# Masked expert inputs: seven and one plain input instead of eight

### What is the reference?

```python
logits = jnp.einsum('bsh,eh->bse', hidden_states, router_w) + router_b
routing_weights = jax.nn.softmax(logits, axis=-1)
_, top_k_indices = jax.lax.top_k(routing_weights, TOP_K)      # TOP_K = 2
mask = jax.nn.one_hot(top_k_indices, E, dtype=hidden_states.dtype).sum(axis=-2)   # E = 8
out = jnp.einsum('bse,ehd,bsd->bsh', mask, expert_w, hidden_states)
out = out + jnp.einsum('bse,eh->bsh', mask, expert_b)
...
h = _layernorm(x, axis=-1) * (1 + cb) + sb
x = x + gb * _L0_ffn_ref(h, ...)
```

### What was edited?

The mask of the last expert is no longer applied. Because a token's masks add up to two, the sum over e of m_e W_e h equals 2 W_7 h plus the sum over the first seven of m_e (W_e - W_7) h. GpSimd takes W_7 from the other seven weights and doubles it, once, in place, behind the third unit's `rstd1`. The masked inputs, the mask rows in DRAM, the spread masks and the selectors have seven experts each. The eighth product of TensorE takes `h2T` as it is and opens the accumulation; the bias product comes second, and the waits for `a_mk` and `v_hm` stand behind the plain product.

```diff
--- before.py
+++ after.py
@@ -18,6 +18,7 @@
 H, D = 8, 16
 S, HALF = 33, 16
 E = 8
+EM = E - 1
 EPS = 1e-5
 NP = 3
 NW = H * S
@@ -116,7 +117,7 @@
         rb = sb("rb", [P, E])
         ebr = sb("ebr", [NP * E, C]); ebs = sb("ebs", [NP * E, NP, C], BF16)
         ebt = sb("ebt", [NP * E, 2, C], BF16); ebp = sb("ebp", [NP * E, C], BF16)
-        sel = sb("sel", [NP * E, E, P], BF16)
+        sel = sb("sel", [NP * E, EM, P], BF16)
         warm = sb("warm", [P, 512], BF16)
         cT = sb("cT", [P, B]); scT = sb("scT", [P, B])
         wmod = sb("wmod", [P, 6 * C])
@@ -153,11 +154,11 @@
         lg = sb("lg", [P, BT, E]); top = sb("top", [P, BT, E]); topi = sb("topi", [P, BT, E], mybir.dt.uint32)
         hit = sb("hit", [P, BT, 2, NP * E], BF16); ident16 = sb("ident16", [P, P], BF16);
         mkT = sb("mkT", [NP * E, BT * P], BF16); mkL = sb("mkL", [NP * E, L], BF16)
-        mkb = [sb(f"mkb{i}", [P, E, BT * P], BF16) for i in range(2)]
-        hm = [sb(f"hm{i}", [P, E, L]) for i in range(2)]
+        mkb = [sb(f"mkb{i}", [P, EM, BT * P], BF16) for i in range(2)]
+        hm = [sb(f"hm{i}", [P, EM, L]) for i in range(2)]
         moeT = sb("moeT", [P, BT * P])
 
-        scratch = nc.dram_tensor("mask_rows", (2, E, BT * P), BF16, kind="Internal").ap()
+        scratch = nc.dram_tensor("mask_rows", (2, EM, BT * P), BF16, kind="Internal").ap()
 
         pT = [bank("pT0"), bank("pT1")]
         pR = [bank("pR0"), bank("pR1")]
@@ -178,7 +179,7 @@
         a_sum1 = sem("a_sum1"); a_mu1 = sem("a_mu1"); a_sq1 = sem("a_sq1"); g_ve1 = sem("g_ve1"); g_rs1 = sem("g_rs1"); a_xn1 = sem("a_xn1")
         v_bs2 = sem("v_bs2"); v_mv2 = sem("v_mv2"); v_ve2 = sem("v_ve2")
         a_mu2 = sem("a_mu2"); a_sq2 = sem("a_sq2"); g_ve2 = sem("g_ve2"); g_rs2 = sem("g_rs2"); a_xn2 = sem("a_xn2")
-        g_nm1 = sem("g_nm1"); g_nm2 = sem("g_nm2")
+        g_we = sem("g_we"); g_nm1 = sem("g_nm1"); g_nm2 = sem("g_nm2")
         t_xT = sem("t_xT"); a_hT = sem("a_hT"); t_hb = sem("t_hb"); a_hs = sem("a_hs")
         t_row = sem("t_row"); a_row = sem("a_row"); a_th = sem("a_th")
         v_sum = sem("v_sum"); v_f = sem("v_f"); v_fp = sem("v_fp"); v_inv = sem("v_inv"); v_lin = sem("v_lin"); a_u = sem("a_u"); a_uR = sem("a_uR")
@@ -284,11 +285,11 @@
                 sp.wait_ge(a_mk, n + 1)
                 if n >= 2:
                     sp.wait_ge(d_mkb[n % 2], 16 * (n // 2))
-                sp.dma_start(scratch[n % 2][:, 0:w], mkT[0:E, 0:w]).then_inc(d_mk, 16)
+                sp.dma_start(scratch[n % 2][:, 0:w], mkT[0:EM, 0:w]).then_inc(d_mk, 16)
                 sp.wait_ge(d_mk, 16 * (n + 1))
                 if n >= 2:
                     sp.wait_ge(v_hm, before(n - 1))
-                sp.dma_start(mkb[n % 2][:, :, 0:w], spread(scratch[n % 2][:, 0:w], [P, E, w], 0)).then_inc(d_mkb[n % 2], 16)
+                sp.dma_start(mkb[n % 2][:, :, 0:w], spread(scratch[n % 2][:, 0:w], [P, EM, w], 0)).then_inc(d_mkb[n % 2], 16)
 
             def store(n):
                 sp.wait_ge(v_out, n + 1)
@@ -339,9 +340,20 @@
                     pool.wait_ge(v_ve2, n - LATE + 1)
                 rstd(n, ve2, rs2, g_rs2, mu2, nm2, g_nm2)
 
+            def expert_weights():
+
+
+                pool.wait_ge(d_late, 32)
+                nc.gpsimd.tensor_tensor(weT[:, 0:EM, :], weT[:, 0:EM, :], spread(weT[:, EM, :], [P, EM, C], 1),
+                                        ALU.subtract).then_inc(g_we, 1)
+                pool.wait_ge(g_we, 1)
+                nc.gpsimd.tensor_scalar(weT[:, EM, :], weT[:, EM, :], 2.0, None, ALU.mult).then_inc(g_we, 1)
+
             for i in range(-2, NU + 2):
                 run(i, -1, rstd2)
                 run(i, 2, rstd1)
+                if i == 0:
+                    expert_weights()
 
         @block.scalar
         def _(act):
@@ -648,7 +660,7 @@
                 on_partitions(ebs, ebt, ebp[:, :], pmask, v_ebp)
 
             def selectors():
-                nc.vector.tensor_copy(sel[:, :, :], spread(ident[0:NP * E, 0:E], [NP * E, E, P], 2)).then_inc(v_ebp, 1)
+                nc.vector.tensor_copy(sel[:, :, :], spread(ident[0:NP * E, 0:EM], [NP * E, EM, P], 2)).then_inc(v_ebp, 1)
 
             def modulation(part):
 
@@ -885,14 +897,15 @@
                 if n >= LATE:
                     for k in quarters:
                         dve.wait_ge(t_mb, 4 * late_image(n, b) + k + 1)
-                        nc.vector.tensor_tensor(hm[b][:, 2 * k:2 * k + 2, :],
-                                                four_banks(k)[:, :].rearrange("p (e l) -> p e l", e=2),
-                                                spread(own, [P, 2, L], 1), ALU.mult).then_inc(v_hm, 1)
+                        ne = min(2, EM - 2 * k)
+                        nc.vector.tensor_tensor(hm[b][:, 2 * k:2 * k + ne, :],
+                                                four_banks(k)[:, 0:ne * L].rearrange("p (e l) -> p e l", e=ne),
+                                                spread(own, [P, ne, L], 1), ALU.mult).then_inc(v_hm, 1)
                     return
                 if b == 0:
                     dve.wait_ge(d_mkb[n % 2], 16 * (n // 2 + 1))
                 nc.vector.tensor_tensor(hm[b][:, :, :], mkb[n % 2][:, :, b * L:(b + 1) * L],
-                                        spread(own, [P, E, L], 1), ALU.mult).then_inc(v_hm, 1)
+                                        spread(own, [P, EM, L], 1), ALU.mult).then_inc(v_hm, 1)
 
             def total(n):
                 dve.wait_ge(t_out, n + 1)
@@ -1114,37 +1127,41 @@
                 for k in range(4):
                     if q > 0:
                         pe.wait_ge(v_hm, masked_before(before(n) + b - 1) + k + 1)
-                    for a in range(2):
+                    for a in range(min(2, EM - 2 * k)):
                         ins = mm(four_banks(k)[:, a * L:(a + 1) * L], sel[:, 2 * k + a, :], mkT_of(n)[:, b * L:(b + 1) * L],
                                  start=True, stop=True)
                     ins.then_inc(t_mb, 1)
 
-            def back_experts(n, b, own=range(E)):
+            def back_experts(n, b, own=range(EM)):
                 img = before(n) + b
                 dst = moe_bank(n)[:, b * L:(b + 1) * L]
                 if own[0] == 0:
-                    back_biases(n, b, dst)
+                    back_plain(n, b, dst)
                 for e in own:
                     if n >= LATE and e % 2 == 0:
                         pe.wait_ge(v_hm, masked_before(img) + e // 2 + 1)
-                    ins = mm(dst, weT[:, e, :], hm[b][:, e, :], start=False, stop=(e == E - 1))
-                if own[-1] == E - 1:
+                    ins = mm(dst, weT[:, e, :], hm[b][:, e, :], start=False, stop=(e == EM - 1))
+                if own[-1] == EM - 1:
                     ins.then_inc(t_moe, 1)
 
-            def back_biases(n, b, dst):
-                if n < LATE:
-                    pe.wait_ge(v_hm, before(n) + b + 1)
+            def back_plain(n, b, dst):
+
                 if b == 0:
-                    pe.wait_ge(a_mk, n + 1)
                     if n == 0:
                         pe.wait_ge(v_ebp, 8)
+                        pe.wait_ge(g_we, 2)
                     if n == LATE:
                         pe.wait_ge(v_x2, NU)
                     elif n == LAST:
                         pe.wait_ge(v_out, LATE)
                     elif n > 0:
                         pe.wait_ge(v_out, n)
-                mm(dst, ebp[:, :], mkT_of(n)[:, b * L:(b + 1) * L], start=True, stop=False)
+                mm(dst, weT[:, EM, :], h2T_of(n)[:, b * L:(b + 1) * L], start=True, stop=False)
+                if b == 0:
+                    pe.wait_ge(a_mk, n + 1)
+                mm(dst, ebp[:, :], mkT_of(n)[:, b * L:(b + 1) * L], start=False, stop=False)
+                if n < LATE:
+                    pe.wait_ge(v_hm, before(n) + b + 1)
 
             def back_out(n):
                 pe.wait_ge(a_moe, before(n + 1))
@@ -1207,7 +1224,7 @@
             mid_y(LAST)
             back_logits(LATE)
             mid_gate(LAST)
-            back_experts(LATE - 1, 1, range(4, E))
+            back_experts(LATE - 1, 1, range(4, EM))
             back_mk(LATE)
             back_mb(LATE, 0)
             back_out(LATE - 1)
@@ -1216,15 +1233,15 @@
             back_experts(LATE, 0, range(4, 6))
             back_logits(LAST)
             back_mb(LATE, 1)
-            back_experts(LATE, 0, range(6, E))
+            back_experts(LATE, 0, range(6, EM))
             back_experts(LATE, 1, range(0, 3))
             back_mk(LAST)
             back_experts(LATE, 1, range(3, 6))
             back_mb(LAST, 0)
-            back_experts(LATE, 1, range(6, E))
+            back_experts(LATE, 1, range(6, EM))
             back_experts(LAST, 0, range(0, 4))
             back_out(LATE)
-            back_experts(LAST, 0, range(4, E))
+            back_experts(LAST, 0, range(4, EM))
             back_out(LAST)
 
 
```

### What does the profiler show before the change?

The page is one execution under the profiler, slowest core; times in us unless marked ns, Lnnn a source line. Parts: engine busy times, 40 slices in busy tenths (PEclk is TensorE's granted clock), DMA queues, the critical chain, the costliest instruction groups (busy, mean ns, idle before and its releaser), DMA issues.

```text
span 294.3 us, 5456 instructions
## 1 busy us (share of the span) xinstructions
PE 264.9 (90%) x1876; PEld 183.4 (62%) x1876; DVE 269.1 (91%) x561; ACT 228.7 (78%) x641; POOL 59.4 (20%) x59
## 2 busy tenths in 40 slices
PE   8999887999798899989999999899999889799995
PEld 3444643975486487737675667647774668476664
DVE  7999999998979999999999999999999999982671
ACT  4885898699897998799879988998879667655310
POOL 4204401800452023402070027002200300000100
PEclk9999998699999999999999999999999999999999
DMA  6640000020004000330015000600050004200101
GB/s 177 198 122 0 0 0 0 2 74 2 0 2 161 2 1 0 68 115 0 2 21 161 0 0 3 183 0 1 2 164 17 1 1 104 78 2 0 36 2 53
DMA packets 12011, 12.93 MB, mean 44 GB/s; under 512 B 1021, under 2 KB 10960, under 8 KB 11216
## 3 DMA queue, kind: packets, MB, share of 16 engines
q1 hardware_dynamic: 11540, 12.19, 14.2%
q10 hardware_dynamic: 444, 0.40, 0.5%
HBM read 10.44 MB, written 2.15 MB: 43 GB/s over the span
## 4 chain that ended last, share of the span: by engine, by line
DVE 53%; issue 15%; PE 15%; ACT 14%; POOL 2%; ACTq 0%; DVEq 0%; POOLq 0%
DVE AT L827 19%; DVE T L791 13%; DVE hm L894 4%; ACT A L496 3%; PE pY L1130 3%; ACT xn L396 2%; ACT c L479 2%; PE pT L1045 2%; DVE x L846 2%; PE pE L1130 2%; DVE mask L762 1%; PE pR L1045 1%; PE pL L1096 1%; DVE prodF L804 1%; ACT T L432 1%
## 5 line engine op out<-in xcount | busy, mean ns | idle before, releaser
L791 DVE COPY_PREDICATED T<-mask,T 128x672 f32<-128x672 int16 (+11 forms) x54 | 83.0, 1538 | 0.5
L827 DVE TENSOR_TENSOR AT<-T,c 128x2064 f32<-128x2064 f32 x32 | 72.3, 2303 | 0.0
L1130 PE MATMUL pE<-hm,late 128*128 128x256 f32 x224 | 52.6, 386 | 0.0
L496 ACT ACTIVATE A<-pT 128x512 f32<-128x512 f32 x64 | 35.1, 602 | 18.1 <-PE pT L1045 17.8
L1130 PEld LDWEIGHTS pE<-hm,late 128*128 128x128 f32 x224 | 41.2, 190 | 6.6
L312 POOL TENSOR_SCALAR ve<-sq 128x4 f32<-128x4 f32 (+1 forms) x14 | 8.8, 630 | 167.9 <-ACT xn L362 167.9
L1045 PE MATMUL pT<-first,AT 128*128 128x128 f32 x256 | 35.9, 286 | 6.2 <-DVE AT L837 6.1
L1045 PEld LDWEIGHTS pT<-first,AT 128*128 128x128 f32 x256 | 29.5, 146 | 13.9 <-DVE AT L837 13.0
L496 ACT ACTIVATE A<-pR 128x512 f32<-128x512 f32 x64 | 35.4, 618 | 0.5 <-PE pR L1045 0.5
L396 ACT ACTIVATE xn<-x,nm,rs 128x128 f32<-128x128 f32 x64 | 26.5, 485 | 10.5 <-POOL nm L320 10.5
L1045 PE MATMUL pR<-first,AT 128*128 128x128 f32 x256 | 34.4, 279 | 0.0
(11 more groups left out here) (145 smaller groups left out, 394.8 us busy)
## 6 DMA issues: line engine op xcount, KB each, us to landing
mkb<-mask_rows SPq DMA_DIRECT2D x6, 1024.0 KB, 5.4
x<-in_x SPq DMA_DIRECT2D x7, 256.0 KB, 5.8
out<-x SPq DMA_DIRECT2D x7, 256.0 KB, 5.7
late<-in_late SPq DMA_DIRECT2D x1, 592.0 KB, 3.8
mkb<-mask_rows SPq DMA_DIRECT2D x1, 512.0 KB, 3.7
x<-in_x SPq DMA_DIRECT2D x2, 128.0 KB, 3.5
wmod<-in_wmod ACTq DMA_DIRECT2D x1, 256.0 KB, 3.7
out<-x SPq DMA_DIRECT2D x2, 128.0 KB, 3.3
```

Source lines behind the costliest of these rows:

```text
L496: nc.scalar.activation(A[b][:, m, 2 * j:2 * j + 2, :].rearrange("p h l -> p (h l)"), four_banks(k)[:, :], ACT.Copy).then_inc(a_A, 1)
L791: nc.vector.copy_predicated(rows[:, :, :, j0:j1], spread(mask[:, k, 0:w, j0:j1], [P, w, H, j1 - j0], 2), rows[:, :, :, j0 + (1 << bit):j1 ...
L827: nc.vector.tensor_tensor(AT[:, bt, :, :].rearrange("p h (j r) -> p h j r", r=BLK), spread(T[n % 2][:, bt, 0:H, 0:NB], [P, H, NB, BLK], 3) ...
L1130: ins = mm(dst, weT[:, e, :], hm[b][:, e, :], start=False, stop=(e == E - 1))
```

### How fast was the old version?

| | |
|---|---|
| time, median of 3 runs | 295.96 us (295.38 to 296.02) |
| the profiled execution: its own time | 296.11 us |
| its span | 294.3 us |
| mean granted TensorE clock | 0.988 |
| TensorE matmul busy | 264.9 us (90%), 1876 instructions |
| VectorE busy | 269.1 us (91%) |
| ScalarE busy | 228.7 us (78%) |
| GpSimd busy | 59.4 us (20%) |
| chain that ended last | DVE 53%, issue 15%, PE 15%, ACT 14%, POOL 2% |
| `hm` from `mkb` and `h2T` | 13 operations, 29.6 us on VectorE |
| load of `mkb` | 1024 KB a unit, 5.4 us to landing |

### Faster or slower?

Slower: a run takes 0.65% more time than it did.

The changed kernel takes 297.4 us (median of 10 runs, 296.12 to 298.48) against 295.35 us for the kernel before (10 runs, 295.16 to 296.02): ratio 1.0065, 95% interval 1.0048 to 1.0082. It is 0.65% slower.

The account below looks back on a forecast made before the run. The prediction took VectorE to set the time between about 60 and 262 us and TensorE at the end. It summed 295.96 - 3.7 - 0.65 + 1.0 = 292.6 us, range 291.2 to 294.8.

Parts of the forecast that it names:

- 13 shorter products give 3.7 us: VectorE's 13 long masked products, cut from 2048 to 1792 elements, save 0.28 us each, 3.7 us in all.
- TensorE and ScalarE keep 2 to 3 us of slack: Between about 60 and 262 us, TensorE (29.65 us busy of 32) and ScalarE (28.93) keep some 2 to 3 us.
- The two engines take turns; VectorE may lose up to 2 us once; I count 1.0: Near 33 us, two added GpSimd operations may hold VectorE up to 2 us once; 1.0 us is counted as loss.
- 0.65 us fall off the end of the chain: At the end, TensorE's selector products go from eight to seven for each of three images, saving an estimated 0.65 us.
- The named way to slower: GpSimd holds VectorE 3 us or more, TensorE's clock falls for longer, TensorE takes over: about 297.5 us; slower at all 0.05.
- the predicted fall of the clock: A shifted start makes TensorE's granted clock fall for longer than in the one stretch already at 0.50; about 297.5 us.

### Why was the prediction wrong?

The forecast was 292.6 us, 1.1% faster; measured were 297.4 us, 0.65% slower.

**The main cause.** The shorter masked products let VectorE reach a pair of 2.3 us products, each with both operands in SBUF (the products `AT`; the second pair of each two-image unit), 0.34 us after GpSimd had begun the power for a layer norm two units on, instead of 1.11 us after. VectorE had come to the router's logits 0.9 us after they were ready; now it was there 0.17 us early, and the pair follows from there. In the traces every such power that began 0.33 to 0.38 us ahead of the pair was held (nine of nine), and of those that began 0.64 to 2 us ahead none was. Here GpSimd was held to the pair's end: the power took 6.00 us instead of 1.01, ScalarE's normalisation of that unit began 6.53 us behind the pair's start instead of 4.97, and the loop back to the next pair, over the attention, the experts and the routing, took 32.24 us a unit where the kernel before takes 31.55. TensorE, which waited for nothing there before, waited 1.31 us for the late normalisation. With the short masked products as the only change the time stayed at 295.62 us, against 295.49, with the same held power; with the changed kernel's squares for that layer norm moved ahead of the scaling of the experts' output on ScalarE, the power took 1.01 us, the units 31.04 us and the kernel 293.77 us (ratio 0.9924). That one swap is worth 1.4% (1.0065 - 0.9924), twice the loss, and it brings most of the forecast gain but not all: 293.77 us against 292.6.

Point by point:

- **"13 shorter products give 3.7 us."** This is the step that failed. The size of one was right (2014 ns from 2280, so 0.27 us each, 3.5 us in all). That all of it counts was read from VectorE being busy 31.76 of 32 us. That share told who sets the time now, not how far off the next loop was, nor that this loop depends on when VectorE's pair starts. Up to the third two-image unit the gain came in (its second pair at 116.25 us against 116.43 in spite of a start 1.3 us late); each of the next three units cost 0.6 to 0.7 us more than before.
- **"TensorE and ScalarE keep 2 to 3 us of slack."** Wrong as a reading of busy shares. Their busy times have slack, and their chain has not: it waits 3.00 us for GpSimd's product where it waited 1.62. In the steady units 5 to 6 us pass in a held GpSimd operation that takes 0.25 to 1.0 us alone (4.88 us before, 6.00 after).
- **"The two engines take turns; VectorE may lose up to 2 us once; I count 1.0."** Right in size for the new operations: a predicated copy went from 1.75 to 2.93 us, and without the operations the last two-image unit's second pair (unit 7's pair from here on) came 1.0 us earlier. The copy lay across the end of the first new GpSimd operation and the start of the second. By medians they are dearer, 297.4 against 295.63 us at different times (ratios 1.0065 and 1.0002, the second with an interval of 0.9967 to 1.0037), and added alone to the kernel before they cost 0.29% (0.01 to 0.56%), 0.9 us. But the prediction saw the turns only where the new work stood. The row it cited showed an old GpSimd product held for 4.45 us inside a pair; the trace has such a product in each of the first five two-image units, 4.45 to 4.88 us, and a change that moves the pair moves that too.
- **"0.65 us fall off the end of the chain."** Twice too large. The prediction took 0.22 us for each of three selector products; one takes 0.11 (three take 0.33 us where four took 0.44), and from the first of them to the end of the chain the kernel is 0.33 us shorter. From unit 7's pair to the end it is 0.7 us shorter (52.3 us against 53.0), near the forecast, but by luck: the rest lies ahead of the selector products, and the kernel with the short masked products alone, which keeps all of them, has it too (31.58 us from unit 7's pair to the first of them, against 32.08).
- **The named way to slower**, a shifted start that lowers TensorE's clock and lets TensorE take over, at 297.5 us, comes near the time by another road, as far as the traces show. The granted clock was 1.00 (2.4 GHz) from 60 to 252 us, the slow units included, the mean was 0.988 before and after, and with the weight operations alone the units kept 31.55 us. Whether the clock has a part in the longer executions is open (see below).
- **TensorE's new order** did no harm that these runs show: with it and long masked products the units are 31.52 us long.

The sum by the traces: at unit 7's pair the changed kernel is 1.2 us late, and the end gives back 0.7 (0.33 of it by the selector products), so its span is 0.5 us longer (294.8 and 294.3). Of the 1.2, the GpSimd operations on the weights are 1.0; the short masked products come out at nothing (unit 7's pair at 241.32 us with and without them), gaining 1.5 us up to unit 3 and giving back as much. The remaining 0.2 may be the cast that fills the selectors, 1.07 us where it was 0.68; no run has it alone.

**What stays open.** The medians differ by 2.05 us and the profiled executions by 0.5 (296.64 and 296.11 us). The trace of before is of an execution 0.8 us above the median of its 10 runs, that of the changed kernel of one 0.8 us below. The changed kernel's executions spread over 2.4 us, those of before beside them over 0.9, and none of the changed kernel's longer ones has a trace, so where they lose their time isn't shown. The one trace of a long execution, of the kernel before with the weight operations added (297.96 us, its median 296.57), has the granted clock at 0.50 (1.2 GHz) from 257 to 259 us, behind unit 7's pair, and 16 expert products take 5.41 us there instead of 3.72. If the later start brings this about, the predicted fall of the clock has a part in the median; the trace of the changed kernel, with 1.00 from 242 to 290 us, doesn't show it.

By the Trainium skill, "SBUF — State Buffer", section "Who interferes with whom", a VectorE instruction with two SBUF inputs contends with a GpSimd one that reads SBUF, the lock is exclusive, and issue order decides who blocks. The traces agree where the first to begin holds the other: a VectorE product of 172 elements took 2.26 us instead of 0.34 when a GpSimd operation of 2.08 us had begun 0.02 us ahead of it, and the power took 6.00 us when a short VectorE product with two SBUF inputs had begun 0.16 us ahead of it, with another such product and the pair directly behind. They don't show the reverse for the power: where it began first, the VectorE product that began in it took its usual 0.32 us and the pair its usual 4.52.

### What carries over to other kernels?

A full engine sets the time only until it is given slack; before counting a saving, find the next loop through the kernel and the operations in it that are cheap alone and long beside others (a GpSimd operation of 4 elements with 4.9 us in the timeline is one). Then ask how far apart the starts of the two colliding operations stand, in every unit and for the short operations in front of a long one too: here GpSimd's power began 1.11 us ahead of the pair before and 0.34 after, and an engine's lateness had kept it safe. If a saving moves one of them, move the other too: here the swap of two groups on ScalarE, no work saved, turned 0.65% slower into 0.76% faster.

### What did the runs show of the hardware?

- A GpSimd operation that begins shortly ahead of a pair of VectorE products with two SBUF inputs isn't safe: begun 0.34 us ahead, a 1.0 us power took 6.00 us. Begun 0.70 us ahead, it took 1.01, though the pair began before it ended. Between the two cases lies the start of two short VectorE products that run directly in front of the pair.
- Whether GpSimd is let in between two VectorE products back to back differs. In the second pairs a product that takes 0.25 us alone took 4.88 us, across both. In the first pair of the kernel before's second two-image unit (76.07 us) the same product, begun 0.79 us into it, took 1.57 us and ended at 78.43, about where the first of the two ends. In front of that pair a power that began inside another product with two SBUF inputs took only 1.35 us. What decides isn't shown.
- VectorE waits for GpSimd as well: its product of 172 elements went from 0.34 to 2.26 us beside a GpSimd subtraction of 896 elements that takes 2.08. In the changed kernel that subtraction took 2.91 us and the multiplication by a constant behind it 1.87 instead of 0.54, and a predicated copy of 1312 elements on VectorE that began 1.33 us before the subtraction's end took 2.93 us instead of 1.75. A predicated copy of 672 elements that began together with the subtraction kept its 1.02 us.
- The fp32 to bf16 cast that fills the selectors takes 1.07 us for 7 x 128 elements and 0.68 us for 8 x 128, and it is 1.07 without the GpSimd operations too: an eighth less data, 57% more time. Its source repeats each of 7 elements 128 times; its output is contiguous. By the Trainium skill, "VectorE: DVE Perf Modes", section "Mode 2×_2P — use both read ports for one tensor", two results a cycle need an outermost dimension that is even, or odd and the same for source and destination. The two times agree with that, if the contiguous output counts as one dimension of 896; no run here tried another layout.
